# A hybrid attention block on Trainium2: half B's R, K, V check without half A's FFN half steps between its operations

**Trace summary.** How to read it: one execution, slowest core, us unless ns; L and a number is a source line. 1 busy time by engine, 2 the same in 40 slices (tenths; PEclk the granted TensorE clock), 3 DMA queues, 4 the chain that set the end, 5 groups by cost and what they waited for, 6 DMA issues and landing times.

```text
span 191.7 us, 3253 instructions; the slowest of 8 cores (189.3 to 191.7 us)
## 1 busy us (share of the span) xinstructions
PE 157.6 (82%) x1037; PEld 122.1 (64%) x1037; DVE 153.0 (80%) x632; ACT 65.7 (34%) x182; POOL 28.5 (15%) x58
## 2 busy tenths in 40 slices
PE   7999979999999998784038883399589999999992
PEld 2656759999899984342013442143479978899992
DVE  1596887665869999998999988999998996547662
ACT  4169225332454540307000037100235543443330
POOL 4255740610100002030000110001100001100000
PEclk9999999999999999999657999579999999999999
DMA  6599100000000000000000000000000000010000
GB/s 90 186 353 311 65 0 2 0 5 0 0 3 2 0 0 3 0 3 0 0 0 2 0 3 0 0 0 0 0 2 5 0 0 5 0 31 0 2 0 27
DMA packets 2818, 5.27 MB, mean 28 GB/s; under 512 B 368, under 2 KB 1648, under 8 KB 2672
## 3 DMA queue, kind: packets, MB, share of 16 engines
q1 hardware_dynamic: 2800, 5.06, 8.6%
HBM read 4.80 MB, written 0.26 MB: 26 GB/s over the span
## 4 chain that ended last, share of the span: by engine, by line
DVE 47%; PE 40%; issue 5%; ACT 3%; POOL 3%; POOLq 0%; DVEq 0%; ACTq 0%
DVE seg_v L1219 11%; PE down_bank L428 11%; DVE warm_u L1209 7%; PE down_bank L319 4%; DVE hidden L1150 3%; PE up_b L307 3%; PE up_a L307 2%; PE up_b L309 2%; PE up_b L308 2%; DVE rkv_u L1209 2%; DVE experts_f L1209 2%; PE up_a L309 2%; PE up_a L308 2%; DVE experts_lo L1039 2%; DVE rkv_u L1245 2%
## 5 line engine op out<-in xcount | busy, mean ns | idle before, releaser
L319 PE MATMUL down_bank<-warmer 128*128 128x512 bf16 x128 | 35.8, 426 | 11.6 <-DVE rkv_u L1209 10.3
L428 PE MATMUL down_bank<-down_w,hidden 128*128 128x128 f32 x256 | 34.5, 278 | 1.7 <-DVE acc L1165 1.1
L428 PEld LDWEIGHTS down_bank<-down_w,hidden 128*128 128x128 f32 x256 | 31.3, 191 | 3.0 <-issue 2.6
L319 PEld LDWEIGHTS down_bank<-warmer 128*128 128x128 bf16 x128 | 13.2, 107 | 27.7 <-DVE rkv_u L1209 10.7
L1219 DVE SCALAR_TENSOR_TENSOR seg_v<-warm_u 128x64 f32<-128x64 f32 (+2 forms) x106 | 20.9, 213 | 0.9
L698 ACT ACTIVATE silu<-up_a 128x256 f32<-128x256 f32 x32 | 12.3, 385 | 22.8 <-PE up_a L309 18.8
L307 PE MATMUL up_a<-x_hi,experts_lo 128*128 128x256 f32 x56 | 18.7, 335 | 1.0 <-DVE hidden L1150 1.0
L307 PE MATMUL up_b<-x_hi,experts_lo 128*128 128x256 f32 x64 | 18.6, 291 | 0.5 <-DVE hidden L1150 0.4
L309 PE MATMUL up_b<-x_lo,experts_hi 128*128 128x256 f32 x64 | 18.0, 281 | 0.0
L308 PE MATMUL up_b<-x_hi,experts_hi 128*128 128x256 f32 x64 | 18.0, 281 | 0.0
L1150 DVE TENSOR_TENSOR hidden<-silu,up_a 128x256 f32<-128x256 f32 x32 | 13.3, 417 | 4.8 <-ACT silu L698 4.7
(11 more groups left out here) (232 smaller groups left out, 297.9 us busy)
## 6 DMA issues: line engine op xcount, KB each, us to landing
experts_f<-in_experts SPq DMA_DIRECT2D x4, 512.0 KB, 10.2
down_w<-in_down SPq DMA_DIRECT2D x1, 1024.0 KB, 12.8
x_tok<-in_x SPq DMA_DIRECT2D x1, 256.0 KB, 3.3
attn_w<-in_attn_w SPq DMA_DIRECT2D x1, 256.0 KB, 5.7
rkvo_w<-in_rkvo SPq DMA_DIRECT2D x1, 256.0 KB, 11.1
lif_w<-in_lif_w SPq DMA_DIRECT2D x1, 256.0 KB, 11.2
lif_f<-in_lif_w SPq DMA_DIRECT2D x1, 256.0 KB, 12.6
out_x<-moe_out SPq DMA_DIRECT2D x2, 128.0 KB, 1.8
```

The lines of the kernel that those rows point to most:

```text
L319: mm(bank[:], warmer[:, 0:P], warmer[:], start=True, stop=True)
L428: last = mm(down_bank[:, at * C:(at + 1) * C], hidden[:, e % 2, c, j * P:(j + 1) * P], down_w[:, e, c], start=(c == 0), stop=(c == CHUNKS ...
```

**Old kernel.**

- median of 3 runs: 193.18 us (192.95 to 193.63)
- profiled execution: 193.51 us, span 191.7 us (core 4)
- PE (TensorE) busy: 157.6 us, 82%
- DVE (VectorE) busy: 153.0 us, 80%
- ACT (ScalarE) busy: 65.7 us, 34%
- POOL (GpSimd) busy: 28.5 us, 15%
- chain that ended last: DVE 47%, PE 40%, issue 5%

**Reference program.**

```python
x = x + attention(layernorm(x))              # linear attention
x = x + moe(layernorm(x))                    # 8 experts, top 2
x = x + srwkv(x)                             # spiking block, below
x = x + moe(layernorm(x))

def lif_step(v, x_t):                        # one time step, in order of t
    v = v + (x_t - v) * 0.5
    s = (v >= 1.0)
    return v * (1.0 - s), s

def srwkv(x):
    R, K, V = x @ Wr.T, x @ Wk.T, x @ Wv.T
    # scan over t: r, k, v = spikes of R, K, V;  h = 0.9 * h + k * v;  y = r * h
    x1 = layernorm(x + y @ Wo.T)
    s1 = lif_scan(x1 @ W1.T + b1)            # 512 wide
    return layernorm(x1 + lif_scan(s1 @ W2.T + b2))
```

**Modification.**

`running` is empty while `rkv_check(B)` is issued, and gets half A's FFN scan back behind it. In the kernel before, the check's `meanwhile()` calls issue ten half steps of that scan (three behind the `keep` operations, three behind the scans, two in `check`, one behind each of the next two operations). They are issued later, by the lines that follow; the counts in these lines stay as they are. No operation is added or left out.

```diff
             ffn_a = ffn_segments(A, LONG)
             alternate(ffn_a, rkv_b)
             go_on(rkv_b)
-            running[:] = [ffn_a]
+            running.clear()
             rkv_check(B)
+            running.append(ffn_a)
             go_on(ffn_a, 6)
             x1_stats(B)
             go_on(ffn_a, 3)
```

**Predicted.** VectorE was taken to set the pace from half B's check through half A's FFN scan, with A's second mixture following. Terms 3.1 + 0.3 - 0.8 - 0.2 = 2.4 us over 193.18 us gave 195.5 us, range 194.4 to 196.4 us.

**Effect.** Change in run time: +1.4%.

| | before | after |
|---|---|---|
| median | 193.25 us (192.95 to 193.63, 4 runs) | 195.53 us (195.39 to 197.34, 4 runs) |
| ratio | | 1.0139, 95% interval 1.0077 to 1.0200 |
| span of the profiled execution | 191.7 us (core 4) | 193.7 us (core 3) |
| DVE busy | 153.0 us | 152.6 us |
| PE busy | 157.6 us | 159.4 us |

The account below looks back on a forecast made before the run.

Parts of the forecast that it names:

- y comes 0.8 us earlier: Half B's check: without ten half steps about 1.3 us goes, about 0.5 us of unfilled hand-overs returns; y about 0.8 us earlier.
- ten more pairs cost 3.1 us: Alternation of both FFN scans: A's ten leftover half steps each pull in one of B, 3.1 us ahead of A's spikes.
- the later fillers cost 0.3 us more: Later fillers: B's scan is further on, so they write the strided scan instead of the warm-up tile, 0.3 us more.
- the mixture gives back 0.2 us at most: Mixture: B's scan ends ten half steps earlier, but TensorE is busy and VectorE already waits; nothing or 0.2 us gained.
- The strongest way not to be slower: Mixture's first experts: VectorE sets the pace, B's ten half steps give back 3.0 us, about 192.7 us; chance of faster 0.07.

**Why the prediction was right, and which terms were off.**

The forecast was 195.5 us, slower by 2.4 us; the kernel takes 195.53 us (195.39 to 197.34), 2.28 us more than before, at a ratio of 1.0139 (1.0077 to 1.0200). The path that it names (y earlier, A's spikes later, and no gain in the mixture to speak of) and its largest term are borne out. That the number lies within 0.03 us of the median is in part luck: the terms were off by 0.05 to 0.20 us each, and not all the same way. Measured in the traces they are +3.05 us for the ten more pairs, +0.16 us at most for the dearer fillers, -0.96 us for the earlier half B, and nothing for the mixture: 2.25 us.

**The main cause.** Ten half steps of half A's FFN scan lost places in half B's check where they were almost free, and now lengthen the one chain that leads to A's spikes. They cost 3.14 us there: with the same kernel but these ten left out, the time is 192.39 us in place of 195.53 us. In the check they cost 0.87 us (192.39 against 193.26 us). Half A's FFN scan is a serial chain; where a half step of it writes the strided scan, the next one starts 0.30 to 0.31 us later, alone or beside one of half B's, since each waits for the one before it. In the check that wait was covered by the check's operations.

**That y comes 0.8 us earlier, and half B's normalisation with it.** Right: counted from the first keep of the check, y starts 0.82 us earlier and x1 of half B is normalised 0.95 us earlier. The extra 0.13 us had not been seen: the half steps between y and the normalisation are now earlier ones, which write the compact warm-up tile and start 0.26 us apart, not 0.30 us. With the ten half steps left out altogether that effect is gone too, and the gain is 0.80 us. All of it reaches the end there: that kernel takes 192.39 us, 0.87 us less than the kernel before.

**That ten more pairs cost 3.1 us.** Right in size: sixteen pairs in place of six move A's spikes from 1.65 us after the start of half B's FFN scan to 4.70 us after it, 3.05 us. The picture behind it was that each half step of A pulls one of B in with it. That is what happens, but it is not what costs: with the ten issued alone, 0.30 us apart, ahead of six pairs, A's spikes come at 18.92 us after the start of the check (18.97 us with sixteen pairs, 16.88 us before), and the time is 195.17 us.

**That the later fillers cost 0.3 us more, since half B's scan is further on.** This term was set without a row to size it by, and it was too large. From A's spikes to the split of the mixture's input (`x_lo`) the dearer fillers cost 0.09 us (19.12 us against 19.03 us; with the ten half steps issued alone, so that the fillers are the cheap ones again, 19.03 us). By the end of the span the difference is 0.16 us in all. That the rest of the dearer half steps is covered by waits for other engines is likely, but was not tried.

**That the mixture gives back 0.2 us at most.** It gave back nothing: counted from the first keep of the check, the changed kernel is 2.18 us behind when the mixture's input is split and 2.25 us at the end. The ten half steps that are no longer in it have become idle time: three `hidden` products in a row wait 1.29, 0.28 and 1.01 us for ScalarE's silu, which waits for TensorE. The strongest way not to be slower, in which VectorE sets the pace of the mixture's first experts and 3.0 us come back, is refuted by these waits, and by the run with the ten issued alone, in which the mixture has as many half steps to fill in as before and the time is 195.17 us all the same.

**Why the slots were cheap.** An operation of VectorE that needs nothing from its neighbour starts 0.07 to 0.08 us before that one has ended (in the kernel before, a half step at 102.79 behind a scan that ends at 102.86). One that waits for its neighbour starts 0.03 to 0.04 us after its end. A half step in front of a waiting operation therefore fills a hand-over that is lost anyway: put back in three such places of the check, it lengthened the distance between the two operations around it by 0.01, 0.02 and 0.00 us. In front of an operation that does not wait it adds its own issue: 0.12 us in one place, and 0.66 us for five put back among the keeps and scans, 0.13 us each. That fits the check as a whole: six of its ten slots are of this dearer kind, six times 0.13 us is 0.78 us, and without the half steps y comes 0.82 us earlier. Alone a half step costs 0.30 us. The Trainium skill, in "VectorE: DVE Perf Modes", section "The DRAIN you can't avoid", says that a next operation that is not held starts before the flush of the one ahead of it is over; these 0.07 us agree. The same section says of eight copies in a row that a semaphore after each one cost nothing extra. Operations that wait do pay here: half steps of one chain, each waiting for the one before it, start 0.30 us apart, and with a second chain between them an operation starts every 0.15 us (two pairs, four operations, in 0.62 us). No run took a semaphore away and left all else, so how much of this is the wait itself stays open; for this kernel the measured distances decide.

**What to carry to other kernels.**

Before an interleaved chain is taken out from between the operations of another, price its half steps at both places: by the difference that they make in the slot, and by the chain's own start-to-start distance where they will stand. The best slots are those in front of an operation that waits for the one ahead of the slot (0 to 0.02 us here, against 0.12 to 0.13 us in front of one that does not wait, and 0.30 us for a half step alone). Filler work that a stage behind gets rid of is a gain only if that stage waits for the same engine, which the releaser of its idle time tells.

**What the runs showed that was not expected.**

With the first six half steps kept in the check, A's spikes came as early as with the last four kept (17.91 and 17.90 us after the first keep of the check). But the slowest core split the mixture's input 0.33 us later (37.28 against 36.95 us), and that kernel took 194.56 us against 194.21 us. Its VectorE waited for TensorE ahead of half A's second normalisation, which other cores of the same run did not do. Timeline of VectorE and TensorE of that core (core 2), and windows of core 2 and core 1 of the same run (last three numbers: granted TensorE clock, DMA share, GB/s):

```profile
131.64 0.50 DVE L1014 BATCH_NORM_STATS2 ln_g_stats<-side 128x6 f32<-128x128 f32 x2 [0.23 <-PE side L589]
```

```profile
128.48 0.37 PE L490 MATMUL side<-mismatch,ones_b 128*1 128x256 bf16 x1 [0.79 <-DVE mismatch L1276]
...
131.39 0.21 PE L589 MATMUL side<-warmer 128*128 128x1 bf16 x1
```

```profile
127.00:131.50 4.50, 3.71 (x14) 1.85 (x13) 4.04 (x19) 0.47 (x2) 0.00 (x0) 0.50 0.00 0
```

```profile
127.00:131.50 4.50, 4.50 (x23) 2.08 (x22) 4.12 (x21) 0.47 (x2) 0.00 (x0) 0.94 0.00 0
```

On core 2 the granted clock was 0.50, the lower level of 1.2 GHz, through this stretch. Its products took 3.12 us there (128.48 to 131.60), and VectorE idled 0.23 us for them. On core 1 the same products took 1.83 us (128.11 to 129.94) at a clock of 1.00, and VectorE came to the normalisation 1.03 us after their end. Core 2's clock had fallen before its TensorE idled for 0.79 us. It was 1.00 from 122 to 125 us, in which TensorE idled up to 123.93 us (2.12 us in all), made four short products and began nine warm-up matmuls (on the tile `warmer`); it was 0.65 from 125 to 126 us and 0.50 from 126 us on. Core 1's clock was 0.50 from 118 to 127 us and rose to 1.00 during its own nine warm-up matmuls.

The 1.03 us of slack of VectorE's chain is thus smaller than the 1.29 us (3.12 against 1.83 us) that the clock's lower level cost TensorE here, and a few tenths of a microsecond of the slowest core depend on it. Whether that explains the whole 0.35 us between the two medians stays open, since there is one profile of each.
